# Six more down projections moved from the attention groups into the feed-forward's tail

## What was changed

LATE goes from 8 to 2, so 32 units are summed in `sums_ps` and two are held back. The tail's loop of down projections has 13 steps instead of 7; behind its seventh step stand group 1's last maxima, group 0's scores 6 to 8, group 2's first maxima and the transposes of group 1's maxima, which came after the loop before. The loop over the groups now begins at group 1. Twelve of the sixteen `late_half` calls go. On ScalarE the bias add of the feed-forward (`finish_ffn(1)`) comes behind the move of group 1's maxima; GpSimd weighs six units more in the tail, and the last two in groups 5 and 6. An exponential's wait on `summed` is computed from SOON, which goes from 26 to 32, and so does the slot of each unit.

```diff
--- before.py
+++ after.py
@@ -46,7 +46,7 @@
 HIDDEN_RING = 24
 DOWN_LAG = 3
 
-LATE = 8
+LATE = 2
 SOON = ALL_UNITS - LATE
 CHUNK, SPREAD_RING = 2, 4
 CHUNKS = B * PAIRS // CHUNK
@@ -273,7 +273,7 @@
         K_APART_AT, MAXIMA_AT, MAX_TURN_AT = ((21, 22), (25, 26), (28, 29)), (24, 25, 26, 27, 28), 30
 
         FIRST_MAXIMA_AT = 32
-        MAXIMA_BEFORE, SCORES_BEFORE = (1, 2, 4, 6), (2, 4, 6)
+        MAXIMA_BEFORE, SCORES_BEFORE = (1, 2, 4, 6, 9), (2, 4, 6)
 
         NORMALISE_AT = 5
         SPLIT_W_AT = (1, 2, 4)
@@ -550,11 +550,9 @@
                 k_set_apart(n + APART - 1)
                 for kb in others:
                     clear_diagonal(n, kb)
-                if n < NG - 1:
+                if NG - 2 - LATE < n < NG - 1:
 
                     pool.wait_ge(max_split, n + 2)
-                    weigh(next(late))
-                if n == NG - 2:
                     weigh(next(late))
 
         @block.scalar
@@ -717,12 +715,11 @@
                     exponentials(n, p)
                 if n:
                     move_sums(n - 1)
-                exponentials(n, 5)
+                for p in range(5, TURN_AT):
+                    exponentials(n, p)
+                move_maxima(n + 1)
                 if n == 0:
                     finish_ffn(1)
-                for p in range(6, TURN_AT):
-                    exponentials(n, p)
-                move_maxima(n + 1)
                 for p in range(TURN_AT, NS):
                     exponentials(n, p)
             n = NG - 1
@@ -1368,63 +1365,63 @@
                 if at == MAXIMA_BEFORE[0]:
                     pe.wait_ge(gate_free, ALL_UNITS)
                     pe.wait_ge(hidden_full, ALL_UNITS)
-                for r in range(4):
+                for r in range(NM):
                     if at == MAXIMA_BEFORE[r]:
                         maxima(1, r)
                 for c in range(3):
                     if at == SCORES_BEFORE[c]:
                         scores(0, 2 * c)
                         scores(0, 2 * c + 1)
+                if at == 9:
+                    scores(0, 6)
+                if at == 10:
+                    scores(0, 7)
+                if at == 11:
+                    maxima(2, 0)
+                if at == 12:
+                    turn_maxima(1)
+                    scores(0, 8)
                 down(k)
+            maxima(2, 1)
+            scores(0, 9)
+            transpose_ffn(1)
+            maxima(2, 2)
+            multiply(0, key_order(0)[0])
+            multiply(0, key_order(0)[1])
             halves = iter([(k, h) for k in range(SOON, ALL_UNITS) for h in range(2)])
 
             def late_half():
                 late_down(*next(halves))
 
-            for n in range(NG - 1):
+            for n in range(1, NG - 1):
                 ahead = n + 2 if n + 2 < NG else None
-                if n:
-                    scores(n, 0)
-                    maxima(n + 1, 3, [1])
-                    scores(n, 1)
-                    maxima(n + 1, 3, [0])
-                    scores(n, 2)
-                    maxima(n + 1, 4, [1])
-                    maxima(n + 1, 4, [0])
-                    scores(n, 3)
-                    scores(n, 4)
-                    multiply(n - 1, key_order(n - 1)[2])
-                    multiply(n - 1, key_order(n - 1)[3])
-                else:
-                    maxima(1, 4)
+                scores(n, 0)
+                maxima(n + 1, 3, [1])
+                scores(n, 1)
+                maxima(n + 1, 3, [0])
+                scores(n, 2)
+                maxima(n + 1, 4, [1])
+                maxima(n + 1, 4, [0])
+                scores(n, 3)
+                scores(n, 4)
+                multiply(n - 1, key_order(n - 1)[2])
+                multiply(n - 1, key_order(n - 1)[3])
                 if ahead:
                     maxima(ahead, 0, [0])
-                else:
-                    late_half()
-                if n:
-                    scores(n, 5)
+                scores(n, 5)
                 if ahead:
                     maxima(ahead, 0, [1])
                 scores(n, 6)
                 scores(n, 7)
                 if ahead:
                     maxima(ahead, 1)
-                else:
-                    late_half()
-                if n:
-                    turn_sums(n - 1)
-                else:
-                    transpose_ffn(1)
+                turn_sums(n - 1)
                 turn_maxima(n + 1)
                 if ahead:
                     maxima(ahead, 2, [1])
-                else:
-                    late_half()
                 scores(n, 8)
                 if ahead:
                     maxima(ahead, 2, [0])
-                else:
-                    late_half()
                 scores(n, 9)
                 multiply(n, key_order(n)[0])
                 multiply(n, key_order(n)[1])
```

## What the kernel has to compute

```python
xn = _layernorm(x)                       # x: (16, 512, 128) float32
x = x + attention(xn, Wq, bq, Wk, bk, Wv, bv, Wo, bo) + ffn(xn, ...)
# attention: 16 heads of 8
scores = einsum('bhqd,bhkd->bhqk', q, k) / sqrt(8) + alibi
weights = softmax(where(causal, scores, -inf))
y = einsum('bhqk,bhkd->bhqd', weights, v); attention = y @ Wo.T + bo
# ffn: 32 experts of width 64, 8 chosen per token, plus a shared one of width 128
topk_w = 2.5 * normalised sigmoid scores of the 8 chosen experts
outs = silu(x @ wg.T) * (x @ wu.T) @ wd.T           # per expert
ffn = (topk_w * outs of the chosen).sum() + shared(xn)
```

## Baseline

| | us |
|---|---|
| median of 3 runs | 175.7 (174.73 to 176.33) |
| profiled execution, its time | 175.85 |
| its span on the slowest core | 174.1 (cores 171.1 to 174.1) |
| TensorE busy | 166.8 (96%) |
| TensorE weight loads busy | 111.4 (64%) |
| VectorE busy | 107.1 (62%) |
| ScalarE busy | 99.3 (57%) |
| GpSimd busy | 94.1 (54%) |

### Profiler output for the unedited kernel

One profiled execution on the slowest core, in us unless ns is written; L12 is line 12 of the kernel. 1 busy time (PEld: TensorE's weight loads), 2 busy tenths in 40 slices (PEclk: granted clock), 3 DMA queues, 4 the chain that ended last, 5 costly groups with the idle time before them and its releaser, 6 DMA issues.

```text
span 174.1 us, 3181 instructions; the slowest of 8 cores (171.1 to 174.1 us)
## 1 busy us (share of the span) xinstructions
PE 166.8 (96%) x1090; PEld 111.4 (64%) x1090; DVE 107.1 (62%) x219; ACT 99.3 (57%) x195; POOL 94.1 (54%) x114
## 2 busy tenths in 40 slices
PE   5999999999999899999999799999999999999993
PEld 2388887886865356665544447676666767668672
DVE  0789888799555444931454877898989886131001
ACT  3368846533654212350724558999999998755410
POOL 4257742690243799999601643777776726363100
PEclk9999999999999999999999969999999999999999
DMA  4899994387047599997765550000000000001002
GB/s 99 195 265 231 274 131 52 59 172 155 19 127 193 161 218 249 240 225 200 214 194 100 103 92 4 0 0 4 2 0 4 0 4 0 0 4 60 0 4 64
DMA packets 12409, 17.92 MB, mean 103 GB/s; under 512 B 2600, under 2 KB 6184, under 8 KB 12200
## 3 DMA queue, kind: packets, MB, share of 16 engines
q1 hardware_dynamic: 11336, 15.58, 35.4%
q0 software_dynamic: 784, 2.00, 7.7%
q10 hardware_dynamic: 272, 0.13, 0.3%
HBM read 13.90 MB, written 0.66 MB: 84 GB/s over the span
## 4 chain that ended last, share of the span: by engine, by line
PE 77%; DVE 7%; DMA 7%; POOL 3%; ACT 2%; issue 2%; SPq 1%; DVEq 0%; POOLq 0%
PE sums_ps L1170 11%; PE sums_ps L1269 11%; PE score_pair L1251 7%; PE quad L1221 6%; PE quad L1179 5%; DMA raw<-wt_rows 5%; PE quad L1089 5%; PE quad L1091 5%; PE quad L1090 5%; PE quad L1200 4%; PE score_pair L1333 3%; PE misc_ps L1251 2%; PE sums_ps L1085 2%; DVE hidden L883 2%; DMA wt_rows<-wt 2%
## 5 line engine op out<-in xcount | busy, mean ns | idle before, releaser
L487 POOL TENSOR_TENSOR hidden<-hidden,raw 128x512 f32<-128x512 f32 x32 | 40.1, 1285 | 5.1 <-DMA raw<-wt_rows 5.0
L543 POOL TENSOR_SCALAR_AFFINE_SELECT hidden<-hidden 128x512 f32<-128x512 f32 x32 | 20.0, 637 | 37.0 <-ACT hidden L698 37.0
L586 ACT ACTIVATE hidden<-quad 128x512 f32<-128x512 f32 x34 | 19.9, 598 | 28.3 <-PE quad L1091 23.7
L698 ACT ACTIVATE hidden<-score_pair 128x512 f32<-128x512 f32 x54 | 30.6, 598 | 9.2 <-PE score_pair L1251 8.6
L927 DVE TENSOR_REDUCE parts<-quad 128x4 f32<-128x1024 f32 x28 | 33.6, 1217 | 3.5 <-PE quad L1221 2.4
L883 DVE TENSOR_TENSOR hidden<-quad,hidden 128x512 f32<-128x512 f32 x34 | 23.1, 688 | 17.1 <-PE quad L1091 8.9
L1089 PE MATMUL quad<-xt_hi,gate_up 128*128 128x512 f32 x66 | 28.5, 431 | 0.2 <-DVE hidden L883 0.2
L1221 PE MATMUL quad<-gate_up,kq_rows 64*128 64x512 f32 (+1 forms) x84 | 25.8, 413 | 1.5 <-DVE parts L927 1.5
L1170 PE MATMUL sums_ps<-hidden,wd 128*128 128x512 f32 x52 | 25.5, 604 | 0.7 <-POOL hidden L487 0.6
L1091 PE MATMUL quad<-xt_lo,gate_up 128*128 128x512 f32 x66 | 26.1, 395 | 0.0
L1090 PE MATMUL quad<-xt_hi,gate_up 128*128 128x512 f32 x66 | 26.0, 394 | 0.0
(11 more groups left out here) (164 smaller groups left out, 239.6 us busy)
## 6 DMA issues: line engine op xcount, KB each, us to landing
raw<-wt_rows SPq DMA_DIRECT2D x30, 256.0 KB, 4.6
kq_rows<-kq_split SPq DMA_DIRECT2D x36, 64.0 KB, 2.4
wd<-in_wd SPq DMA_DIRECT2D x1, 1088.0 KB, 8.7
raw<-in_wg SPq DMA_DIRECT2D x3, 256.0 KB, 6.4
raw<-in_wu SPq DMA_DIRECT2D x3, 256.0 KB, 8.4
kq_rows<-in_fixed POOLq DMA_DIRECT2D x4, 192.0 KB, 4.6
kq_rows<-kq_split POOLq DMA_DIRECT2D x12, 64.0 KB, 3.6
raw<-wt_rows SPq DMA_DIRECT2D x4, 128.0 KB, 3.6
```

The lines of the kernel that those rows point to most:

```text
L487: pool.tensor_tensor(slot, slot, spread[:, c % SPREAD_RING, r % CHUNK, :], ALU.mult).then_inc(weighted, 1)
L698: act.activation(weight_pieces(chunk, pair), score_pieces(chunk, bank("score", n, p)), ACT.Exp).then_inc(score_free, 1)
```

## Timing with the edit

The kernel now needs 1.2% less time.

| | before | after |
|---|---|---|
| median | 176.01 us (174.73 to 176.72, 4 runs) | 173.48 us (173.21 to 174.28, 4 runs) |
| ratio, 95% interval | | 0.988 (0.984 to 0.992) |
| profiled execution, its time | 175.85 us | 173.32 us |
| its span on the slowest core | 174.1 us | 171.6 us |
| spans of the eight cores | 171.1 to 174.1 us | 170.1 to 171.6 us |

The kernel became 1.2% faster. Thirteen calls of `late_half` go with the change, not twelve: of the four halves that stay, the last is done by the loop behind the calls.

What follows compares the result with a forecast made beforehand. The prediction took TensorE to set the end where the change acts, with ScalarE pacing the middle groups. It summed 175.7 + 3.2 (tail) - 5.5 (late halves) = 173.4 us, range 171.6 to 175.6.

Steps and rivals of the forecast that it cites:

- The tail's term: Tail ahead of group 1: six more down projections 5.2 us, less 2.5 filled, plus 0.5 new waits, 3.2 us later.
- The price of a down projection: Tail: one down projection costs 0.43 x 2 = 0.86 us on TensorE's chain, six add 5.2 us.
- The room: Tail, 94 to 104 us: idle 0.8 and 0.8 us plus 1.5 us for the clock, 3.1 us, 2.5 counted as filled.
- regained clock: Tail, 98 to 104 us: TensorE's 5.2 busy us ran at a granted clock of 0.72, worth 1.5 us.
- The new waits of ScalarE: Tail: third chunk's exponentials wait for 28 summed units, the feed-forward's bias add for all 32; 0.5 us more.
- The opposite outcome: ScalarE passes on the whole delay, clock still falls: tail grows 5.2 + 1.0 us, last group gains only 4.0; 176.9 us.
- The middle groups: Groups between tail and late halves: run at ScalarE's pace, busy 9.50 of 10 us, keep their length and only shift.
- The late gain: Groups 6 and 7: twelve late halves of 0.53 us go, 6.4 us; two covered short waits, so 5.5 us gained.

## Review

### Why the prediction was right in its sum, and which terms were off

**The main cause.** The time fell because twelve late halves left the last two groups, which saved more than six more down projections cost in the tail. Taking the twelve halves away alone made the kernel 6.5 us faster (175.66 to 169.12 us); doing the tail's part alone, with the halves kept, made it 5.1 us slower (175.66 to 180.74). The measured gain is 2.1 to 2.5 us, by the ratio 0.988 and by the medians 176.01 and 173.48. It has two parts. On a core whose clock was full before (core 6), the stages give -6.6 + 5.7 = -0.9 us, and over all eight cores -6.8 + 5.7 = -1.1; the average end of such cores, where both kernels ran beside each other, moved from 172.3 to 171.1 us, 1.2 us. The other part is the slowest core's clock. In 33 of 36 executions of before some core had a mean granted clock of 0.991 or lower, which in the four such cores that were profiled was a fall to half the clock in the tail; in 30 of them the slowest core was such a one, and of 80 cores of after in ten executions none was. With one useless matmul put into the first of two waits in the tail of before, no core of 80 fell any more and the kernel took 175.03 us against 175.66. That is 0.6 us for the clock, or 1.0 against another run of before at 176.07; 0.7 follows from the tail alone, whose cores at full clock lost 5.8 us where the metric lost 5.1. Together 1.2 + 0.6 to 1.0 is 1.8 to 2.2 us. What is left of the 2.1 to 2.5 is no larger than the spread between executions. The size of the clock's part is bounded and not shown, since the interval of the run with the useless matmul (0.9949 to 1.0001) reaches 1.

**The tail's term failed.** The prediction gave the tail 5.2 us for six down projections, less 2.5 for idle time and a low clock, plus 0.5 for new waits: 3.2. Measured, it was 5.7 on core 6, whose clock was full in both traces. Three things were mis-sized:

- The price of a down projection, 0.8 us. 0.86 us was read where down projections followed other matmuls of 128 rows. In the tail they alternate with maxima and scores of 64 rows, and one behind such a change takes 1.05 to 1.07 us. Two of the new six follow their like and four a change: 2 x 0.86 + 1.06 + 1.05 + 1.05 + 1.07 = 6.0 us. The chain of before already had one at 1.06 us behind maxima of 64 rows.
- The small pieces between them, 0.9 us. From the last old down projection, at 96.0 us in both, to the end of group 0's first multiplies, TensorE was busy 5.1 of 6.7 us before and 12.0 of 12.4 after. The difference of 6.9, less the 6.0 of the down projections, leaves 0.9 us. A part of it is seen: a pair of score matmuls of 64 rows took 0.48 us between down projections, and 0.32 where two pairs stood together. The rest is not attributed.
- The room, 0.8 us. Less the new waits, 2.0 us were to be filled, 1.5 of the room being regained clock, because the profiled core showed 0.72 in 98 to 104 us. That size was right for such a core (24.4 us for the stage against 22.9), but it was one of two in eight; the others had nothing to regain. What was filled is idle time alone, 1.2 us, from 1.6 to 0.4.

With three of the down projections put back to back the stage took 28.2 instead of 28.7 us, with the same work, so the changes between 64 and 128 rows are a real cost. TensorE's timeline of after, core 6, shows it behind scores of 64 rows:

```profile
98.62 0.30 PEld L1167 LDWEIGHTS sums_ps<-hidden,wd 128*128 128x128 f32 x2 [0.19 <-issue]
98.62 1.13 PE L1167 MATMUL sums_ps<-hidden,wd 128*128 128x512 f32 x2
```

The down projection takes 1.06 us of the chain where one takes 0.86 behind its like, a difference of about 0.19, and one weight load takes 186 to 192 ns in this trace: it is as if the first load were not covered, which is not shown. The Trainium skill, in "TensorEngine Tiling (Array Packing)", Key Properties, says that a change of the tiling mode drains TensorE. The trace agrees so far as time is lost there, about 0.19 us at a change from 64 rows to 128; it does not show the draining itself.

**The new waits of ScalarE were there, and were cheap.** The exponential of the third chunk did wait for a later down projection, 4.65 us (97.79 us instead of 95.06 on core 6), and the bias add of the feed-forward stood on the chain before group 1. TensorE had down projections to do meanwhile: its idle time was 0.4 us in the last stretch before group 1, near the 0.5 forecast. The opposite outcome that the prediction named, a whole delay passed on with the clock still falling, did not come: the clock stayed full. That case was also added up wrongly: 175.7 + 6.2 - 4.0 is 177.9 us and not 176.9.

**The middle groups only shifted.** As forecast, groups 1 to 5 took 38.4 us in both traces. That they run at ScalarE's pace, as the prediction says, is not shown: ScalarE is busy 9.50 of 10 us there and TensorE 10.00, and the chain that ended last goes through TensorE alone between 108 and 140 us.

**The late gain was under-sized.** Twelve halves were counted at 0.53 us each, 6.4 us, and 0.9 us taken off because some seemed to cover waits, which left 5.5. Measured were 6.6 on core 6, 2.6 in group 6 and 4.0 behind, and 6.8 over the eight cores. The price was the term that was off: 0.53 had been read from eight matmuls in a row, and behind matmuls of 64 rows or 32 columns a half took 0.64 us on the chain. The sixteen halves took 9.1 us of the chain before and the three left on it 1.7 after. Of these 7.4 us 0.5 to 0.8 came back as waits, for the copy of the heads on VectorE (0.70 us) among them, so what was taken off for waits was about right. ScalarE's wait before the last group fell from 1.85 to 0.51 us: it had been waiting for TensorE.

**The sum was right by compensation.** 173.4 us was forecast and 173.48 measured. The tail was too cheap by 2.5 us, the late groups by 1.1 to 1.3 us in the other direction, and the clock, which stood in the tail's term at 1.5 us for every core, acted on the slowest core alone, with 0.6 to 1.0 us. That these met so closely was luck; that the late groups save more than the tail costs was not.

### What to carry to other kernels

Price a matmul from the places where it stands behind the same kind of neighbour as it will after the move; a price read from a run of its like leaves out what a change of tile costs, here 0.2 us for each down projection or half behind matmuls of another row or column count. On eight cores, look at the clock of every core before counting a regained clock: it belongs to the metric only as far as the slowest core has it. Moving work from a stage in which TensorE sets the pace into one in which it waits pays for the idle time that is there, here 1.2 us, and for what the work costs in either form: the same six units took about 7 us of TensorE as halves and 6.0 as whole down projections, and 0.9 us more went into the small pieces between them.

### What the runs showed of the hardware

Two waits of less than a microsecond preceded a fall to 1.2 GHz for about three microseconds, in a kernel whose TensorE is busy for 96% of the span: on core 3 of before it waited 0.85 and 0.69 us, was busy 0.75, 0.40, 0.95 and 0.35 us in the four microseconds from 96 to 100 us, and then the clock was 0.50. But the mean clock was 0.991 or lower on only 73 of 288 cores of 36 executions, with the same program; core 6 of the same profile had the same two waits and kept its full clock. What decides between them is open. One more matmul, 1.13 us long, in the first wait brought that to none of 80, although a wait of 0.70 us remained. TensorE's timeline of that kernel, core 6:

```profile
99.53 0.49 PE L1221 MATMUL quad<-gate_up,kq_rows 64*128 64x512 f32 x1 [0.70 <-DVE parts L927]
```

The Trainium skill, in "TensorE: Matmul & The Clock Gate", What's actually happening, says that activity releases the throttle and that its state follows how busy TensorE has been. The runs agree: the fall came behind the two waits of 0.85 and 0.69 us, and stayed away where the first of them held work (none of 80 cores).
